# The mask between nodes in the last stage: added by VectorE on the way out of PSUM, or by TensorE into it

## The edit

The mask products are gone, and each score product starts and ends its own accumulation. VectorE adds the mask while it writes each bank to a new SBUF tile `sm` (two tiles, used in turn), takes the maxima from `sm`, and ScalarE reads `sm` for the exponentials. TensorE's scores of the next visit wait for these additions instead of for the exponentials. The last normalisation writes into `z` instead of a tile `y` of its own, and the output is stored from `z`; the wait for the store of the unit before moves from the normalisation to the step that fills `z`.

```diff
@@ -1698,6 +1698,7 @@
         wrow = qk[:, :, :].rearrange("p a b -> p (a b)")[:, 0:10 * D].rearrange("p (o d) -> p o d", o=10)
         top = [s.sb(f"top{i}", [WR, H]) for i in range(2)]
         ntop = [s.sb(f"ntop{i}", [WR, H]) for i in range(2)]
+        sm = [s.sb(f"sm{i}", [WR, 2, 2 * WR]) for i in range(2)]
         pr = [s.sb(f"pr{i}", [WR, H, WR]) for i in range(4)]
         den = [s.sb(f"den{i}", [WR, H]) for i in range(4)]
         rden = [s.sb(f"rden{i}", [WR, H]) for i in range(4)]
@@ -1713,7 +1714,6 @@
         mv = s.sb("mv", [HH, 2, 2])
         dev = s.sb("dev", [HH, 2])
         rdev = s.sb("rdev", [HH, 2])
-        y = s.sb("y", [HH, 2, D])
         p_a = [s.ps(f"pa{i}", [P, 512]) for i in range(BANKS)]
         p_sc = [s.ps(f"psc{e}", [P, 512]) for e in range(2)]
         p_q = s.ps("pq", [P, 512])
@@ -1749,6 +1749,7 @@
         qk_ps = s.sem("qk_ps")
         qk_done = s.sem("qk_done")
         sc_ps = s.sem("sc_ps")
+        masked = s.sem("masked")
         top_done = s.sem("top_done")
         ntop_done = s.sem("ntop_done")
         pr_done = s.sem("pr_done")
@@ -1976,11 +1977,7 @@
                 def scores(v, i, x):
 
                     if past(v, 1):
-                        eng.wait_ge(pr_done, v)
-                    for e in range(2):
-
-                        eng.matmul(p_sc[e][0:WR, 0:2 * WR], t.ident_b[0:WR, 0:WR], mask[:, :],
-                                   start=True, stop=False)
+                        eng.wait_ge(masked, v * 2)
                     if x % 4 == 0:
                         eng.wait_ge(qk_done, i * 12 + x + 4)
                     at = slice(WR * x, WR * x + WR)
@@ -1988,7 +1985,7 @@
                         for e in range(2):
                             rows = slice(HD * e, HD * e + HD)
                             mm = eng.matmul(p_sc[e][0:WR, WR * b:WR * b + WR], qk[rows, b, at],
-                                            qk[rows, 2 + b, at], start=False, stop=(b == 1))
+                                            qk[rows, 2 + b, at], start=True, stop=True)
                             if b == 1:
                                 mm.then_inc(sc_ps, 1)
 
@@ -2130,7 +2127,7 @@
                         eng.wait_ge(shr_ps, v - 3)
                         eng.wait_ge(rden_done, v - 3)
                     for h in range(H):
-                        ins = act(pr[x % 4][:, h, :], p_sc[h % 2][0:WR, WR * (h // 2):WR * (h // 2) + WR], ACT.Exp,
+                        ins = act(pr[x % 4][:, h, :], sm[x % 2][:, h % 2, WR * (h // 2):WR * (h // 2) + WR], ACT.Exp,
                                   bias=ntop[x % 2][:, h:h + 1], scale=HD ** -0.5,
                                   accum_out=den[x % 4][:, h:h + 1])
                     ins.then_inc(pr_done, 1)
@@ -2208,7 +2205,7 @@
                     eng.wait_ge(y_done, i + 1)
                     for half in range(2):
                         rows = (HH, UN - HH)[half]
-                        eng.dma_start(out[bass.ds(first[half], rows), :], y[0:rows, half, :]).then_inc(y_out, 16)
+                        eng.dma_start(out[bass.ds(first[half], rows), :], z[0:rows, half, :]).then_inc(y_out, 16)
 
                 def take_keeps(k, lo, hi):
 
@@ -2340,15 +2337,18 @@
                     eng.wait_ge(sc_ps, v * 2 + 2)
                     if past(v, 2):
                         eng.wait_ge(ntop_done, v - 1)
+                        eng.wait_ge(pr_done, v - 1)
                     for e in range(2):
+                        v_.tensor_tensor(sm[x % 2][:, e, :], p_sc[e][0:WR, 0:2 * WR], mask[:, :], ALU.add
+                                         ).then_inc(masked, 1)
+                    for e in range(2):
+                        eng.wait_ge(masked, v * 2 + 1 + e)
                         v_.tensor_reduce(top[x % 2][:, e:H:2],
-                                         p_sc[e][0:WR, 0:2 * WR].rearrange("p (b m) -> p b m", b=2),
+                                         sm[x % 2][:, e, :].rearrange("p (b m) -> p b m", b=2),
                                          AXX, ALU.max).then_inc(top_done, 1)
 
                 def over(v, x):
                     eng.wait_ge(top_done, v * 2 + 2)
-                    if past(v, 2):
-                        eng.wait_ge(pr_done, v - 1)
                     v_.tensor_scalar(ntop[x % 2][:, :], top[x % 2][:, :], -HD ** -0.5, None,
                                      ALU.mult).then_inc(ntop_done, 1)
 
@@ -2380,7 +2380,7 @@
                     else:
                         eng.wait_ge(xb_done, i + 1)
                         if past(i, 1):
-                            eng.wait_ge(y_done, i)
+                            eng.wait_ge(y_out, i * 32)
                         ins = v_.tensor_tensor(z[:, :, :].rearrange("p h c -> p (h c)"), p_n[0:HH, 0:2 * D],
                                                xb[:, :, :].rearrange("p h c -> p (h c)"), ALU.add)
                     ins.then_inc(g_done, 1)
@@ -2404,10 +2404,8 @@
                     eng.wait_ge(dev_done, i + 1)
                     v_.reciprocal(rdev[:, :], dev[:, :]).then_inc(rdev_done, 1)
                     eng.wait_ge(rdev_done, i + 1)
-                    if past(i, 1):
-                        eng.wait_ge(y_out, i * 32)
                     for half in range(2):
-                        ins = v_.tensor_scalar(y[:, half, :], z[:, half, :], mv[:, half, 0:1], rdev[:, half:half + 1],
+                        ins = v_.tensor_scalar(z[:, half, :], z[:, half, :], mv[:, half, 0:1], rdev[:, half:half + 1],
                                                ALU.subtract, ALU.mult)
                     ins.then_inc(y_done, 1)
```

## The computation

```python
transformed = jnp.einsum('ni,rio->rno', x, W) + b[:, None, :]
msgs = transformed[edge_types, src]
agg = jnp.zeros((N_REL, num_nodes, D_OUT), x.dtype).at[edge_types, dst].add(msgs)
s = jnp.transpose(agg, (1, 0, 2))                       # 6250 x 6 x 256
q, k, v = jnp.split(s @ in_proj_w.T + in_proj_b, 3, axis=-1)   # each 6250 x 6 x 4 x 64
scores = jnp.einsum('nrhd,nshd->nhrs', q, k) / np.sqrt(hd)
probs = jax.nn.softmax(scores, axis=-1)
attn = jnp.einsum('nhrs,nshd->nrhd', probs, v).reshape(num_nodes, N_REL, D_OUT)
aggregated_output = (attn @ attn_out_w.T + attn_out_b).mean(axis=1)
out = (aggregated_output + x) @ proj_w.T + proj_b
x = _layernorm(x + out)                                 # the last normalisation
```

## The kernel as it stood

| what | value |
| --- | --- |
| time, median of 3 runs | 5309.54 us (5306.39 to 5313.23) |
| span of the profiled execution | 6485.7 us |
| instructions in the profile | 135,713 |
| mean granted TensorE clock | 0.919 of full speed |
| PE busy, whole span | 5220.5 us (80%) |
| DVE busy | 4026.9 us (62%) |
| POOL busy | 3450.1 us (53%) |
| ACT busy | 2464.8 us (38%) |

### One profiled run, no edit

How to read it: one execution, slowest core, us unless ns; L and a number is a source line. 1 busy time by engine, 2 the same in 40 slices (tenths; PEclk the granted TensorE clock), 3 DMA queues, 4 the chain that set the end, 5 groups by cost and what they waited for, 6 DMA issues and landing times. The chain is left out here.

```text
span 6485.7 us, 135713 instructions
## 1 busy us (share of the span) xinstructions
PE 5220.5 (80%) x35890; PEld 3523.2 (54%) x35891; DVE 4026.9 (62%) x12083; ACT 2464.8 (38%) x9191; POOL 3450.1 (53%) x3692
## 2 busy tenths in 40 slices
PE   5567777777777777787789578888888988888888
PEld 3345555555555555555545245555555555555555
DVE  4546666666666666666677356666666666666663
ACT  3333444444444444444422023333343433343334
POOL 3355555555555555555534465555555555555550
PEclk8879888999899999999989789999999999999998
DMA  4467666666666666666556444444444444444341
GB/s 142 135 181 212 186 190 188 192 190 189 190 189 191 190 190 191 188 190 185 176 173 219 129 135 121 127 125 127 124 129 125 131 122 124 124 127 124 115 125 32
DMA packets 530784, 1012.12 MB, mean 156 GB/s; under 512 B 78704, under 2 KB 316228, under 8 KB 530482
## 3 DMA queue, kind: packets, MB, share of 16 engines
q0 software_dynamic: 222064, 682.28, 36.7%
q1 hardware_dynamic: 183208, 177.93, 8.7%
q10 hardware_dynamic: 125274, 149.65, 7.6%
HBM read 877.62 MB, written 135.15 MB: 156 GB/s over the span
## 5 line engine op out<-in xcount | busy, mean ns | idle before, releaser
L932 POOL DMA_INDIRECT at_kv<-kv_rows,at_idx x1760 | 1674.8, 952 | 1236.3 <-remote 493.0
L1912 POOL DMA_INDIRECT rm_xg<-tx_rows,rm_src x1568 | 1489.3, 950 | 1172.1 <-PE rm_pa L1959 551.8
L1959 PE MATMUL rm_pa<-rm_xg,rm_oh 128*126 x3750 | 1116.5, 417 | 236.4 <-issue 105.0
L2325 DVE SCALAR_TENSOR_TENSOR rm_acc<-rm_acc,rm_kp,rm_pa 126x256 f32<-126x256 f32 x1875 | 897.3, 479 | 474.1 <-PE rm_pa L1959 161.7
L1959 PEld LDWEIGHTS rm_pa<-rm_xg,rm_oh 128*126 128x126 f32 x3750 | 659.6, 197 | 600.4 <-issue 509.5
L1123 ACT ACTIVATE at_ex<-at_p_s,at_ntop 128x128 f32<-128x128 f32 x1760 | 501.4, 367 | 1049.3 <-DVE at_ntop L1201 723.1
L1064 PE MATMUL at_p_o<-at_kv,at_pt 128*64 128x129 f32 x7040 | 602.4, 288 | 227.7 <-issue 196.4
L1029 PE MATMUL at_p_k<-g_ident,at_kv 128*128 128x128 f32 x3520 | 549.5, 302 | 210.0 <-issue 119.5
L1219 DVE SCALAR_TENSOR_TENSOR at_acc<-at_acc,at_fac,at_p_o 128x129 f32<-128x129 f32 x1760 | 612.7, 348 | 155.7 <-remote 82.6
L1193 DVE TENSOR_REDUCE at_cmax<-at_p_s 128x4 f32<-128x512 f32 x440 | 301.1, 684 | 602.9 <-DMA pre_rows_i<-pad_edge_type,pre_edge_i 572.2
L2133 ACT ACTIVATE rm_pr<-rm_psc,rm_ntop 126x126 f32<-126x126 f32 x1200 | 421.7, 364 | 628.1 <-DVE rm_ntop L2352 411.8
(11 more groups left out here) (315 smaller groups left out, 6969.0 us busy)
## 6 DMA issues: line engine op xcount, KB each, us to landing
at_row<-rows ACTq DMA_DIRECT2D x220, 256.0 KB
agg_rows<-rm_acc SPq DMA_DIRECT2D x300, 126.0 KB
rm_st<-agg_rows ACTq DMA_DIRECT2D x75, 504.0 KB
rm_srow<-agg_rows ACTq DMA_DIRECT2D x75, 504.0 KB
tx_rows<-up_tx SPq DMA_DIRECT2D x49, 768.0 KB, 3.6
at_kv<-kv_rows,at_idx POOLq DMA_INDIRECT x1760
rm_xg<-tx_rows,rm_src POOLq DMA_INDIRECT x1568
sums<-at_acc SPq DMA_DIRECT2D x196, 64.5 KB
```

Of the source, the lines that this page charges most:

```text
L932: eng.indirect_dma_start(out=kv[j][:, c, 16:16 + KV], out_offset=None, in_=t.kv, in_offset=bass.IndirectOffsetOnAxis(ap=idx[:, o:o + 1], a ...
L1912: eng.indirect_dma_start(out=xg[:, g % XR, :], out_offset=None, in_=t.tx, in_offset=bass.IndirectOffsetOnAxis(ap=of[:, g:g + 1], axis=0),) ...
L1959: eng.matmul(p_a[q % BANKS][0:WR, 0:D], oh[:, q % OR, :], xg[:, bass.ds(at[q], 1), :].rearrange("p g c -> p (g c)"), start=True, stop=True ...
L2325: v_.scalar_tensor_tensor(acc[:, q % AR, :], acc[:, (q - 1) % AR, :], kp[0:WR, q % AR:q % AR + 1], p_a[q % BANKS][0:WR, 0:D], ALU.mult, AL ...
```

## A guess before measuring

The prediction took TensorE's stream of products as nearest to the bound in the last stage. From 5309.5 us it took 121 for the mask products and added 55 for the additions: about 5,245 us, between 5,170 and 5,350.

## Measured

Change in run time: +0.42%.

The kernel with the change took 5331.49 us (median of 4 runs, 5327.97 to 5341.86), against 5309.09 us before in the same comparison: ratio 1.0042, 95% interval 1.0028 to 1.0056. It is slower by 22 us; 5,245 us and a gain of 64 us had been forecast. The profiled execution of the kernel after has a span of 5328.4 us, almost its time without the profiler, where that of before was stretched to 6485.7 us.

The account below looks back on a forecast made before the run.

Parts of the forecast that it names:

- TensorE's stream is nearest to being the bound in the last stage: Last stage, 300 visits: TensorE busy 444 us of a typical 500, VectorE 325 and waiting for it.
- the mask products are worth their 121 us of busy time: TensorE's two mask products a visit: their removal gains 121 us, counted in full, 149 us at most.
- the earlier release of the score banks: Score banks in the last stage come free earlier: worth next to nothing, mask products waited 1.2 us for the exponentials.
- the additions take 473 ns each, 284 us, and a fifth, 55 us, ends on the path: VectorE's 600 added additions from PSUM to SBUF: about 284 us busy, about 55 us of it on the path.
- VectorE has 1.8 us a visit to spare before the maxima: VectorE waits 535 us before the maxima, nearly all for scores; this hides most of the additions' 0.95 us a visit.
- the normalisation in place changes nothing: Last normalisation, written into z: no cost, as the store it waits for was issued eight visits before.
- VectorE pacing half of the visits: Rival, last stage: half the 284 us paid, half the 149 us gained, about 5,377 us; chance of slower 0.29.

## Afterwards

### Why the prediction was wrong

The change made the kernel 0.42% slower (1.0028 to 1.0056): 5331.5 us against 5309.1. **The main cause:** VectorE's additions cost 62 to 67 us, while the mask products that they replace had cost only 35 to 39 us. The forecast was 5,245 us.

- *The forecast: TensorE's stream is nearest to being the bound in the last stage, so time that leaves it is gained.* The bound is right: with only the normalisation changed, TensorE was busy 487 of 500 us there. The second half is not: part of what left came back as waiting.
- *The forecast: the mask products are worth their 121 us of busy time, in full.* This is the step that failed, and it alone moves the sum by 84 us. Taken away alone, with nothing in their place, they gave 37 us (5270.7 against 5308.1 us). The 121 us were the sum of durations that overlap: one pair shifted the scores by 0.21 us (median of 296 visits) and not by 0.40, TensorE's busy time in the stage fell by 51 us, and 20 us of that turned into idle time (with the additions in place 57 us, and 25 us of it), in part while TensorE waited for ScalarE's copy of the shares (39.6 us before, 48.5 after the removal).
- *The forecast: the earlier release of the score banks is worth next to nothing.* In the undisturbed profile the mask products had waited 1.5 us for the exponentials, so there was nothing to gain.
- *The forecast: the additions take 473 ns each, 284 us, and a fifth, 55 us, ends on the path.* They took 411 ns. The page "VectorE: DVE Perf Modes" of the Trainium skill, in its section on the TRN2 errata, gives (N + 151) / 0.96 ns for an fp32 `tensor_tensor`, found exact at 512 and 2048 elements; an estimate by it for 252 elements is 420 ns. The trace's 411 ns, with the mask in bf16, lies 2% below. The cost was 62 us with the mask products in place and 67 us without, about a quarter of 600 x 0.411 = 247 us. This term was nearly right, in part by luck: the fifth was a guess, the additions were priced too high and their share on the path too low. The way it acts was right as far as it is seen: TensorE's wait for the running sums rose from 2.0 us to 42.0 us in the stage, and where the mask products stayed, to 24.9 us. Additions that nobody reads, at the same place and without any mask, cost the same 67 us, so neither TensorE's waiting for them nor the exponentials' slower reads (388 ns from SBUF, 365 from PSUM) are needed to explain it.
- *The forecast: VectorE has 1.8 us a visit to spare before the maxima, nearly all of it waiting for the scores, and that hides most of the additions.* This failed too. The time was read from a profiled execution 22% longer than the runs, and read wrongly: of 535.4 us of waiting the row puts 130.4 down to the scores and 389.6 to another core or an unknown queue. In the undisturbed profile of the kernel with only the normalisation changed the waiting ahead of the maxima is 147.4 us over 300 visits, 0.49 us a visit, less than the two additions of a visit take (0.73 us as a pair), and VectorE was already busy 379 of 500 us. The greater spare time lay behind the maxima: 268.7 us of waiting for TensorE's chunk products. Additions that nobody reads cost 41 us when they were moved there, behind the visit's first two running sums, and not 67.
- *The forecast: the normalisation in place changes nothing.* Right: with that change alone the kernel took 5308.1 us against 5313.9, ratio 0.999 (0.9981 to 1.0).
- *The forecast's strongest way to slower was VectorE pacing half of the visits, 5,377 us.* It named the engine, but not the state: TensorE still leads, with 472 of 500 us busy against VectorE's 412. The time ended on the slower side mainly because the gain was a third of the forecast.

The sum with the measured terms: 5309 less 37 us for the mask products and plus 62 us for the additions is 5,334 us, less up to 6 us for the normalisation; measured 5331.5.

What stays open: TensorE's wait for the running sums explains only part of what the additions cost. It rose by 56 us beside a cost of 67 us with the unread additions ahead of the maxima, by 24.5 beside 41 with them later, by 36.5 beside 67 in the kernel after, and by 23 beside 62 where the mask products stayed. In each of these profiles another 11 to 20 us is shown as longer busy time of TensorE, whose product times are modelled, and up to 12 us as a longer wait for ScalarE's copy of the shares. Why those grow no run shows. Nor was the wait itself taken away, by more than three PSUM slots for the chunk products, to see how much of the cost goes with it.

### What to carry to other kernels

Price a short product that you take out of a dense TensorE stream by how far it pushes the next product's start, read from the timeline, and not by its busy time; then allow for part of it to come back as a wait for the next slower neighbour. Work moved to a second engine that feeds the first through a few buffers need not be free because that engine has "slack" on average: here a quarter of it reached the end of the kernel, and its place in the engine's fixed order made the difference between 41 and 67 us. Slack counts where the work stands, so ask how long the engine waits just there, and for whom. Before you read slack from a profile, compare its span with the time of the runs; where it is much longer, the idle times are not those of the kernel.

### What the runs showed of the hardware

- ScalarE's exponential of 126x126 took 365 ns from PSUM and 388 ns from SBUF, but the read of the accumulator behind it 203 ns and 186 ns: an exponential with its read cost nearly the same either way, 568 and 574 ns.
- VectorE's addition of 126x252 took 411 ns with one operand in PSUM and 416 ns with both in SBUF; the maxima over the same elements 413 ns from PSUM and 403 ns from SBUF.
- The 600 bf16 products with 252 columns, shown as 274 ns each, moved what came behind them by 0.21 us a pair, and all 600 were worth 37 us of the kernel's time.
- The profiled execution of the kernel before had a span of 6485.7 us, though its runs took 5309 us; that of the kernel with only the normalisation changed had 5305.2 us. TensorE's wait for the running sums was 96.8 us in the first and 2.0 us in the second.
